# Keys and queries projected as dims by tokens in fp32 and rotated across partitions, in a decoder layer on eight cores

## The chip, the cores and the metric

One Trainium2 chip, all eight cores. Each core computes two of the sixteen sequences and shares nothing with the others. The time is that of the slowest core, in microseconds (us) on the device; the rows shown are of the core that was slowest in the profiled execution (core 7).

## What is computed

A decoder layer: each of its three parts normalises x (layernorm without weights) and adds its result to x. Only the first part is touched. It is self-attention over 128 tokens, with 32 query heads and 8 key and value heads of 64 dims:

```
proj = layernorm(x) @ W_qkv                      # 256 -> 32*64 queries, 8*64 keys, 8*64 values
q, k = rope(q), rope(k)                          # x1*cos + x2*sin, -x1*sin + x2*cos
attn = softmax([where(mask, -inf, q k^T / 8), sink])[..., :-1]
x   += (attn @ v) @ W_out
```

x1 and x2 are the first and the last 32 dims of a head. Of the 32 angles only 16 differ from zero, so half of the dims pass through unrotated. The second part is attention to a latent context of 128 tokens, whose weights are folded together in the kernel, and the third is a layer of 8 experts.

## The kernel before

**Units.** The work is cut into 12 units: n = 0 to 3 are the self-attention of the core's first sequence (batch 0), n = 4 to 7 that of its second (batch 1), n = 8 to 11 the latent attention. A self unit has 8 query heads. For each: scores on TensorE (`scores`, L496), masked maxima on VectorE (`peaks`, L946), exponentials on ScalarE (L1235), the division by their sum on GpSimd (`normalise`, L1417), transposition of the weights (L421), the product with the values (L532), its split in two halves of fp32r for an exact product, and the output projection (`project_out`, L428, L430, L438). The sequence of work is written out by hand for each engine, in a loop over n in which unit n's scores stand beside unit n-2's transposition and unit n-3's values. Into the same loop are put pieces of weight folding for the second part (lists MID, EARLY, LATE: g, b, at, a, n, cq).

**Projections.** `PROJ` lists six banks of 512 columns: k, q0 to q3, v. For batch 0 each is two fp32 matmuls, with the tokens as the stationary side (`project`, L461), so that the result has tokens on the partitions. ScalarE and VectorE meanwhile split each block of weights in a high and a low half of fp32r (`split`, L1177 and L892), and batch 1 uses the halves in six matmuls (L428, L434, L438). Where each is made is set by `self_inputs` (L66): k, q0 and q1 of batch 0 ahead of the loop, q2 and q3 in round 0, v in round 1, and batch 1's in rounds 2 to 5.

**Rotation.** Of each projected k or q, ScalarE copies the unrotated dims with the layernorm's scale (`take_plain`, L1203), VectorE multiplies the others by cos and sin (`rotate`, L915, two instructions), and VectorE (for k and q0 of batch 0, L926) or GpSimd (for all else, L1426) adds. TensorE then transposes the result in four steps (`turn_qk`, L478, recorded as L421) and ScalarE copies it from the bank (`take_qk`, L1209, L1214). That is done ten times.

**Banks and queues.** Two PSUM banks `proj_ps` go in turn to all that is projected or folded (`BANKS`), and two `turn_ps` to all that is transposed (`TURNS`); a user of a bank waits until the one two places ahead has been read. All transfers are issued by SyncE in one order: x, the identity, the weights in 512 KB chunks through six `stage` buffers, constants, and then chunks whose buffer has to come free, or whose place in SBUF has. Its waits stand in that order: w_out's chunks for the split and the projection of the first weights, `wq` for projections of batch 1, `wo` for the second fold g.

Of the kernel before, what the change touches and what calls it, by code (L numbers as in the profile page):

```python
# [31 lines left out]
P = 128  # L32
D = 256
DC = D // P
# [11 lines left out]
WARM = (0, 0)  # L46

PROJ = ["k", "q0", "q1", "q2", "q3", "v"]
ROPED = ["k", "q0", "q1", "q2", "q3"]
NPROJ, NROPE = len(PROJ), len(ROPED)  # L50

ROPE_BUF = {"k": 0, "q0": 1, "q1": 2, "q2": 0, "q3": 2}
ROPE_BEFORE = {"k": 3 - NROPE, "q0": 1 - NROPE, "q1": 4 - NROPE, "q2": 0, "q3": 2}
# [3 lines left out]

# [6 lines left out]
def self_inputs(n):  # L66

    b, u = divmod(n, SU)
    own = lambda *what: [(b, w) for w in what]
    next_ = lambda *what: [(b + 1, w) for w in what if b + 1 < NB]  # L70
    if n >= SELF:
        return [], [], []
    return [(own("q2", "q3") if b == 0 else own("q2"), own("q2"), own("q1")),
            (own("v") if b == 0 else own("q3", "v"), own("q3"), own("q2")),
            (next_("k", "q0"), next_("k", "q0"), own("q3")),
            (next_("q1"), next_("q1"), next_("k", "q0"))][u]

TURNS = [("ln", 0), ("k", 0), ("q0", 0)]  # L80

BANKS = [("proj", 0, s) for s in range(3)]
# [6 lines left out]
for _n in range(10):  # L89
    _made, _, _turned = self_inputs(_n)  # L90
    _qk = [(_w, _b) for _b, _w in _turned] + ([("ln", 1)] if _n == 1 else [])
    _weights = [("p0", _n - 2), ("p1", _n - 2)] if _n >= 2 else []
    TURNS += _weights + _qk if _n == 3 else _qk + _weights
    TURNS += {5: [("kv", 0)], 7: [("ln", 2)], 8: [("kv", 1)]}.get(_n, [])
    _banks = [("proj", _b, PROJ.index(_w)) for _b, _w in _made]
    BANKS += _banks[:1] + MID.get(_n, []) + EARLY.get(_n, []) + _banks[1:] + LATE.get(_n, [])
# [5 lines left out]
def decoder_layer(nc, x, ctx, wqkv, wout, sink, wqr_t, wkr_t, wkcq_t, wq, wkckv, wo_t, router, norm_w,  # L102
                  experts, ident, mask, rope, rope_c, tri, out):
    with ExitStack() as stack:
# [16 lines left out]
        wqkv_sb = [w[:].rearrange("p (s c n) -> p s c n", s=NPROJ, c=DC) for w in big_w]  # L121
# [20 lines left out]
        rope_sb = sb("rope_sb", [P, 2, 2, 16])  # L142
        rope_c_sb = sb("rope_c_sb", [P, 2, HD])
# [10 lines left out]
        xn_whole = sb("xn_whole", [P, DC, P])  # L154
# [13 lines left out]
        q_t = [sb(f"q_t{i}", [P, 4, P]) for i in range(2)]  # L168
        k_t = [sb(f"k_t{i}", [P, SU, P]) for i in range(2)]
# [4 lines left out]
        roped = [sb(f"roped{i}", [P, 8, 4, 16]) for i in range(3)]  # L174
        fold_b = [over("fold_b0", [P, 512], F32, "xn", 0), over("fold_b1", [P, 512], F32, "roped1", 0)]
        rot = [sb(f"rot{i}", [P, 2, 8, 2, 16]) for i in range(2)]
# [39 lines left out]
        w_hi, qkv_lo, wout_lo, expert_lo = [sem(f"w_{x}") for x in ("hi", "qkv_lo", "wout_lo", "expert_lo")]  # L216
# [5 lines left out]
        plain_out, rot_done, roped_done, qk_turned = sem("plain_out"), sem("rot_done"), sem("roped_done"), sem("qk_turned")  # L222
        k_ready, q_ready = sem("k_ready"), sem("q_ready")
# [38 lines left out]
        def split_lo(k):  # L262

            if k < SPLIT_OUT:
                return qkv_lo, k + 1
            return (wout_lo, k - SPLIT_OUT + 1) if k < SPLIT_FFN else (expert_lo, k - SPLIT_FFN + 1)
# [7 lines left out]
        def wait_turn_bank(pe, *item):  # L274
# [7 lines left out]
            elif kind == "k":  # L282
                pe.wait_ge(k_ready, which + 1)
            elif kind[0] == "q":
                pe.wait_ge(q_ready, SU * which + int(kind[1]) + 1)
# [9 lines left out]
        def wait_proj_bank(pe, *item):  # L295
# [5 lines left out]
            if kind == "proj" and PROJ[which] == "v":  # L301
                pe.wait_ge(v_out, BANKS[i][1] + 1)
            elif kind == "proj":
                pe.wait_ge(rot_done, NROPE * BANKS[i][1] + which + 1)
# [27 lines left out]
        def queries_of(n):  # L332
            return q_t[n % 2]
# [1222 lines left out]
```

## Time and profile before

| | us |
|---|---|
| median of 3 runs (lowest, highest) | 157.78 (157.32, 158.02) |
| the profiled execution | 159.21 |
| its span, slowest core (the eight cores) | 157.3 (153.2 to 157.3) |

The span runs from the first to the last instruction of a core. In the rows, PE is TensorE, PEld its loading of stationary operands, DVE VectorE, ACT ScalarE, POOL GpSimd, SPq SyncE's queue; L12 is line 12 of the kernel. A row of the timeline gives the start, the length, the engine, the line, the operation, what it writes and reads, and how many were merged into it; in brackets the idle time of the engine ahead of it and what ended that. TensorE's clock (PEclk) is the granted share of 2.4 GHz.

### The profile page before, as it was taken

What the parts mean: (1) busy time and instruction counts of PE and PEld (TensorE: products, weight loads), DVE (VectorE), ACT (ScalarE), POOL (GpSimd) and SP (SyncE); (2) the same over time, 40 slices, a digit from 0 to 9 for tenths busy, and PEclk for the clock granted to TensorE, in tenths of its full rate; (3) what the DMA queues carried; (4) which work ended last, traced back from release to release, by engine and by line L of the source; (5) the groups of instructions that cost most, each with busy time, mean ns of one, the idle gap of its engine ahead of it and who ended that gap; (6) DMA issues with size and microseconds to landing.
All of it is one profiled execution on the core that took longest, in us unless ns stands there. A gap on an engine that the chain in (4) does not pass through costs nothing.

```text
span 157.3 us, 2958 instructions; the slowest of 8 cores (153.2 to 157.3 us)
## 1 busy us (share of the span) xinstructions
PE 133.7 (85%) x942; PEld 97.6 (62%) x942; DVE 97.4 (62%) x423; ACT 99.9 (63%) x305; POOL 62.9 (40%) x57
## 2 busy tenths in 40 slices
PE   0139869889895999999994999999999769999993
PEld 0023453568673867667673996568687436889972
DVE  0804791987491673851969634456807998768961
ACT  3023738899869479784884298997777852262720
POOL 0003040494895725980934408295083540033000
PEclk9999987999999999999999599999999999999999
DMA  4789999990299906998000000000000000000011
GB/s 90 129 256 330 245 202 221 232 360 34 56 291 299 387 38 183 263 260 351 17 4 0 0 0 0 4 0 0 6 2 2 0 0 4 0 0 2 0 35 35
DMA packets 5552, 17.07 MB, mean 108 GB/s; under 512 B 1472, under 2 KB 2368, under 8 KB 5056
## 3 DMA queue, kind: packets, MB, share of 16 engines
q1 hardware_dynamic: 5536, 16.87, 37.8%
q8 instruction: 8, 0.13, 0.3%
q14 instruction: 8, 0.07, 0.1%
HBM read 16.61 MB, written 0.26 MB: 107 GB/s over the span
## 4 chain that ended last, share of the span: by engine, by line
PE 52%; SPq 13%; DVE 12%; DMA 9%; ACT 9%; issue 3%; ACTq 0%; DVEq 0%
DMA stage<-in_wout 9%; PE turn_ps L421 7%; PE pv_ps L532 5%; SPq L396 5%; PE score_ps L496 5%; ACT probs L1235 5%; PE proj_ps L627 5%; PE y_ps L428 4%; PE y_ps L430 3%; PE y_ps L438 3%; PE proj_ps L590 3%; DVE root_fix L813 2%; SPq L374 2%; PE proj_ps L428 2%; PE proj_ps L438 2%
## 5 line engine op out<-in xcount | busy, mean ns | idle before, releaser
L1235 ACT ACTIVATE probs<-probs,neg_peak 128x129 f32<-128x129 f32 (+1 forms) x96 | 37.2, 393 | 2.4 <-DVE neg_peak L946 2.4
L1417 POOL TENSOR_TENSOR probs<-probs,inv_sum 128x1024 f32<-128x1024 f32 (+2 forms) x14 | 22.7, 1622 | 14.8 <-DVE inv_sum L962 14.8
L1435 POOL TENSOR_TENSOR big_w_lo<-stage,big_w_hi 128x1024 fp32r<-128x1024 f32 x6 | 14.2, 2370 | 20.8 <-ACT big_w_hi L1177 20.8
L461 PE MATMUL proj_ps<-stage,xn_whole 128*128 128x512 f32 x24 | 14.8, 766 | 4.4 <-DMA stage<-in_wqkv 4.4
L1235 ACT ACTIVATION_READ_ACCUMULATOR probs<-probs,neg_peak 128x1 f32 x96 | 18.3, 191 | 0.0
L946 DVE CUSTOM_DVE_ANT_0 probs<-score_ps,mask_sb,probs 128x128 f32<-128x128 f32 x64 | 18.1, 346 | 0.0
L421 PEld LDWEIGHTS turn_ps<-ident_sb,probs 128*128 128x128 f32 x112 | 12.4, 141 | 8.7 <-issue 7.9
L421 PE MATMUL turn_ps<-ident_sb,probs 128*128 128x128 f32 x112 | 16.5, 278 | 1.1 <-POOL probs L1417 1.1
L1426 POOL TENSOR_TENSOR roped<-rot 128x128 f32<-128x128 f32 x16 | 10.7, 685 | 15.7 <-DVE rot L915 15.5
L1177 ACT ACTIVATE big_w_hi<-stage 128x1024 fp32r<-128x1024 f32 x12 | 12.6, 1052 | 3.8 <-DMA stage<-in_wqkv 3.8
L496 PE MATMUL score_ps<-k_t,q_t 64*128 64x128 f32 x192 | 13.9, 284 | 0.7 <-ACT q_t L1214 0.7
L496 PEld LDWEIGHTS score_ps<-k_t,q_t 64*128 64x128 f32 x192 | 11.7, 187 | 3.4 <-issue 2.0
L943 DVE MEMSET gate_keeper<- 128x1 f32 x24 | 1.4, 59 | 18.6 <-PE score_ps L496 18.6
L461 PEld LDWEIGHTS proj_ps<-stage,xn_whole 128*128 128x128 f32 x24 | 5.7, 255 | 11.0 <-issue 11.0
L915 DVE SCALAR_TENSOR_TENSOR rot<-proj_ps,ln_also,rope_sb 128x256 f32<-128x256 f32 x16 | 7.0, 476 | 8.9 <-ACT roped L1203 8.9
L1255 ACT ACTIVATE head_out_hi<-pv_ps 128x512 fp32r<-128x512 f32 x12 | 7.1, 594 | 6.8 <-PE pv_ps L532 6.7
L1435 POOL TENSOR_TENSOR wout_lo<-stage,wout_hi 128x1024 fp32r<-128x1024 f32 x4 | 9.5, 2374 | 4.5 <-ACT wout_hi L1177 4.5
L892 DVE TENSOR_TENSOR head_out_lo<-pv_ps,head_out_hi 128x512 fp32r<-128x512 f32 x12 | 8.2, 682 | 4.4 <-ACT head_out_hi L1255 4.4
L892 DVE TENSOR_TENSOR big_w_lo<-stage,big_w_hi 128x1024 fp32r<-128x1024 f32 x6 | 8.1, 1357 | 3.7 <-ACT big_w_hi L1177 3.7
L1214 ACT ACTIVATE q_t<-turn_ps 128x512 f32<-128x512 f32 x8 | 4.7, 592 | 6.9 <-PE turn_ps L421 6.8
L421 PE MATMUL turn_ps<-ident_sb,roped 128*128 128x128 f32 x40 | 6.9, 298 | 2.1 <-POOL roped L1426 1.8
L532 PE MATMUL pv_ps<-probs_t,v_n 128*64 128x512 f32 x32 | 8.6, 617 | 0.0
(160 smaller groups left out, 309.3 us busy)
## 6 DMA issues: line engine op xcount, KB each, us to landing
stage<-in_wqkv SPq DMA_DIRECT2D x6, 512.0 KB, 8.8
stage<-in_experts SPq DMA_DIRECT2D x6, 512.0 KB, 12.8
stage<-in_wout SPq DMA_DIRECT2D x4, 512.0 KB, 12.9
wq_sb<-in_wq SPq DMA_DIRECT2D x2, 1024.0 KB, 6.8
wo_sb<-in_wo_t SPq DMA_DIRECT2D x1, 2048.0 KB, 12.2
wkcq_sb<-in_wkcq_t SPq DMA_DIRECT2D x2, 768.0 KB, 19.8
wqr_sb<-in_wqr_t SPq DMA_DIRECT2D x1, 768.0 KB, 15.3
wkr_sb<-in_wkr_t SPq DMA_DIRECT2D x1, 512.0 KB, 22.1
```

The lines of the kernel that those rows point to most:

```text
L421: return nc.tensor.transpose(dst, src, ident_sb[:])
L428: nc.tensor.matmul(ps, left[0], right[0], start=start and i == 0, stop=False)
L461: last = nc.tensor.matmul(proj_bank("proj", b, seq)[:], xn_whole[:, c, :], chunk[:, c, :], start=c == 0, stop=c == DC - 1)
L496: last = nc.tensor.matmul(score_ps[j][:, m * P:(m + 1) * P], queries_of(n)[rows_j, m, :], k_t[b][rows_j, u, :], start=True, stop=True)
L532: last = nc.tensor.matmul(pv_ps[j * HD:(j + 1) * HD, :], values, probs_t[j][:], start=True, stop=True)
L892: return nc.vector.tensor_tensor(dst, whole, hi.bitcast(F32), ALU.subtract)
L946: last = nc.vector.tensor_tensor_reduce(out=rows[buf][:, h, 1:P + 1], in0=score_ps[half][:, i * P:(i + 1) * P], in1=(mask_sb if masked els ...
L1177: nc.scalar.activation(split_place(k)[0], place, ACT.Copy).then_inc(w_hi, 1)
L1235: last = nc.scalar.activation(rows[buf][:, h, 0:count], rows[buf][:, h, 1:1 + count], ACT.Exp, bias=neg_peak[:, buf, h:h + 1], scale=-1.0, ...
L1417: nc.gpsimd.tensor_tensor(probs[n % 4][:, heads, :], probs[n % 4][:, heads, :], inv_sum[:, n % 4, heads][:, :, None].to_broadcast([P, coun ...
L1426: last = nc.gpsimd.tensor_tensor(dst[:, :, t, :], rot[i % 2][:, 0, :, t, :], rot[i % 2][:, 1, :, 1 - t, :], ALU.add)
L1435: nc.gpsimd.tensor_tensor(lo, landing(k)[0], hi.bitcast(F32), ALU.subtract)\
```

## The change

Keys and queries are now projected with the weights as the stationary side and the tokens of both batches (256 columns) as the moving one, so that they come out as dims by tokens, as the scores want them. Nothing is transposed afterwards and nothing of these weights is split: all of it is plain fp32. To rotate in this layout, the dims that belong together must sit on neighbouring partitions, so ScalarE copies each weight chunk with its dims interleaved (`pair_dims`), and a shuffle of partitions on VectorE swaps the neighbours. The work is cut in ten pieces (k and each q, two halves of 4 heads' dims, both batches). The tables of cos and sin are transposed and multiplied by the layernorm's scale once. Batch 0's half of a piece is finished by VectorE, batch 1's by GpSimd. k, q0 and v of batch 0 are made ahead of the loop, q1 and v of batch 1 in round 0, q2 in round 1, q3 in round 2, and none later.

```diff
-PROJ = ["k", "q0", "q1", "q2", "q3", "v"]
+PROJ = ["k", "q0", "v", "q1", "q2", "q3"]
+FIRST_PIECES = [("k", 0), ("k", 1), ("q0", 0), ("q0", 1), ("v", 0)]
+UNIT_PIECES = {0: [("q1", 0), ("q1", 1), ("v", 1)], 1: [("q2", 0), ("q2", 1)], 2: [("q3", 0), ("q3", 1)]}
+PARTNER = [row ^ 1 for row in range(32)]
...
# SyncE
-                if k >= NSTAGE:
+                if NSTAGE <= k < NSTAGE + NPROJ:
+                    what = PROJ[k - NSTAGE]
+                    sp.wait_ge(*((projected, piece_number("v", 1)) if what == "v" else (paired, pairings(what, 1))))
+                elif k >= NSTAGE:
                     sp.wait_ge(*split_lo(k - NSTAGE))
-                    if k - NSTAGE < NPROJ:
-                        sp.wait_ge(projected, k - NSTAGE + 1)
...
+            sp.dma_start(rope_sb[:], rope).then_inc(ld_rope, 16)
             sp.dma_start(ident_sb[:], ident).then_inc(ld_ident, 16)
-            load_chunk(0, wqkv[:, 0])
-            sp.dma_start(rope_sb[:], rope).then_inc(ld_rope, 16)
+            halves = [w.rearrange("p (c h n) -> p h c n", c=DC, h=2) for w in (landing(0)[0], wqkv[:, 0])]
+            for half in range(2):
+                sp.dma_start(halves[0][:, half], halves[1][:, half])\
+                    .then_inc((ld_first_half, ld_stage[0])[half], 16)
...
-            sp.wait_ge(projected, NPROJ + PROJ.index("q0") + 1)
+            sp.wait_ge(projected, piece_number("q3", 1))
             sp.dma_start(wq_sb[:, 0:8], wq[:, 0:8]).then_inc(ld_wq[0], 16)
...
-            sp.wait_ge(projected, NPROJ + PROJ.index("q2") + 1)
             sp.dma_start(wq_sb[:, 8:16], wq[:, 8:16]).then_inc(ld_wq[1], 16)
# TensorE
+            def project(what, half, between=nothing):
                 seq = PROJ.index(what)
+                wait_proj_bank(pe, "proj", what, half)
+                pe.wait_ge(paired, pairings(what, half))
+                chunk = paired_w[:, ROPED.index(what)].rearrange("p c m j e a -> p c m (j e a)")
+                for m in range(2):
                     for c in range(DC):
+                        last = nc.tensor.matmul(proj_bank("proj", what, half)[:, m * NB * P:(m + 1) * NB * P],
+                                                chunk[:, c, 2 * half + m],
+                                                xn_whole[:, c].rearrange("p b t -> p (b t)"),
+                                                start=c == 0, stop=c == DC - 1)
+                    if m == 0:
+                        between()
+                last.then_inc(projected, 1)
...
             def scores(n):
-                    pe.wait_ge(q_ready, n + 1)
-                    if u == 0:
-                        pe.wait_ge(k_ready, b + 1)
+                    pe.wait_ge(roped[b], roped_piece(f"q{u}", 1) + 1)
...
+            for b in range(NB):
+                turn_norm(b)
+            turn_rope()
+            pe.wait_ge(xn_t_ready, NB)
+            for what, which in FIRST_PIECES:
+                if (what, which) == ("k", 0):
+                    project(what, which, turn_scales)
+                else:
+                    make(what, which)
             for n in range(10):
                 scores(n)
                 if n == 8:
                     project_out(4)
                 if n >= 3:
                     weigh_values(n - 3)
+                for what, which in UNIT_PIECES.get(n, []):
+                    make(what, which)
                 if n >= 2:
                     turn_weights(n - 2, MID.get(n, ()) if n < 9 else ())
...
# VectorE
+                nc.vector.tensor_copy(rs_wide, ln_rs[0][:, :, 0:1].to_broadcast([P, NB, P])).then_inc(rs_ready, 1)
...
+            def scale_rope():
+                dve.wait_ge(rope_turned_out, 1)
+                dve.wait_ge(rs_turned, 1)
+                scales = turn_bank("rs", 0)[:, 0:NB * P].rearrange("p (b t) -> p b t", b=NB)
+                nc.vector.tensor_tensor(scaled_rope[:], scales[:, None].to_broadcast([P, 2, NB, P]),
+                                        rope_t[:, :, None].to_broadcast([P, 2, NB, P]), ALU.mult)\
+                    .then_inc(rope_scaled, 1)
+
+            def rope_piece(what, half):
+                i = roped_piece(what, half)
+                bank = proj_bank("proj", what, half)[:].rearrange("p (m b t) -> p m b t", m=2, b=NB)
+                swap, into = partner[i % 2], roped_into(what, half)
+                dve.wait_ge(projected, piece_number(what, half))
+                if i == 0:
+                    dve.wait_ge(rope_scaled, 1)
                 if i >= 2:
+                    for b in range(NB):
+                        dve.wait_ge(roped[b], i - 1)
+                nc.vector.stream_shuffle(swap[:], bank, PARTNER).then_inc(swapped, 1)
+                nc.vector.tensor_tensor(into, bank, scaled_rope[:, 0][:, None].to_broadcast([P, 2, NB, P]), ALU.mult)\
+                    .then_inc(cos_done, 1)
+                dve.wait_ge(swapped, i + 1)
+                nc.vector.tensor_tensor(swap[:, :, 0], swap[:, :, 0],
+                                        scaled_rope[:, 1, 0][:, None].to_broadcast([P, 2, P]), ALU.mult)\
+                    .then_inc(sin_done[0], 1)
+                dve.wait_ge(cos_done, i + 1)
+                dve.wait_ge(sin_done[0], i + 1)
+                nc.vector.tensor_tensor(into[:, :, 0], into[:, :, 0], swap[:, :, 0], ALU.add).then_inc(roped[0], 1)
...
             for n in range(10):
                 peaks(n, middle=[lambda: take_heads(6)] if n == 9 else ())
...
+                for what, half in UNIT_PIECES.get(n, []):
+                    if what != "v":
+                        rope_piece(what, half)
                 if n >= 2 and n not in (3, 7, 9):
                     take_weights(n - 2)
# ScalarE
+            def pair_dims(what, halves=(slice(0, 4),)):
+                place, loaded = landing(PROJ.index(what))
+                for heads in halves:
+                    act.wait_ge(*(loaded if heads.stop == 4 else (ld_first_half, 16)))
+                    for c in range(DC) if len(halves) == 2 else (slice(0, DC),):
+                        src = place.rearrange("p (c m j a e) -> p c m j e a", c=DC, m=4, j=2, a=2)[:, c, heads]
+                        last = nc.scalar.activation(paired_w[:, ROPED.index(what), c, heads], src, ACT.Copy)
+                    last.then_inc(paired, 1)
...
+            for k in range(NB):
+                take_tokens(k)
+            act.wait_ge(rope_turned, 1)
+            nc.scalar.activation(flat(rope_t), turn_bank("rope", 0)[:, 0:2 * P], ACT.Copy).then_inc(rope_turned_out, 1)
+            pair_dims("k", (slice(0, 2), slice(2, 4)))
+            pair_dims("q0")
+            take_values(0)
+            pair_dims("q1")
...
                 def between():
+                    if n == 0:
+                        take_values(1)
+                    if n < 2:
+                        pair_dims(f"q{n + 2}")
# GpSimd
+            def rope_piece(what, half):
+                i = roped_piece(what, half)
+                swap, into = partner[i % 2], roped_into(what, half)
+                pool.wait_ge(swapped, i + 1)
+                nc.gpsimd.tensor_tensor(swap[:, :, 1], swap[:, :, 1],
+                                        scaled_rope[:, 1, 1][:, None].to_broadcast([P, 2, P]), ALU.mult)\
+                    .then_inc(sin_done[1], 1)
+                pool.wait_ge(cos_done, i + 1)
+                pool.wait_ge(sin_done[1], i + 1)
+                nc.gpsimd.tensor_tensor(into[:, :, 1], into[:, :, 1], swap[:, :, 1], ALU.add).then_inc(roped[1], 1)
...
             for n in range(12):
                 if n:
                     normalise(n - 1)
+                for what, half in UNIT_PIECES.get(n, []):
+                    if what != "v":
+                        rope_piece(what, half)
```

The interleaved weights (`paired_w`) and the rotated queries of all units (`q_both`) lie where the split weights lay; `wq` and the experts, which come there later, wait for the last projection and for the scores that read the queries. `split` by VectorE, `take_plain`, `rotate`, `turn_qk` and `take_qk` are gone, and so is batch 1's late layernorm transposition: both batches' tokens are transposed and copied at the start.

## Rows read from the trace of the kernel before

**Rows 1.** The page: engines over the whole span.

```profile
PE 133.7 (85%) x942; PEld 97.6 (62%) x942; DVE 97.4 (62%) x423; ACT 99.9 (63%) x305; POOL 62.9 (40%) x57
```

**Rows 2.** The chain of waits: where the first sequence's attention ends.

```profile
79.31 0.49 PE y_ps L438 x4
79.82 0.44 DVE X L856
```

**Rows 3.** Timeline of PE, 9.5 to 34 and 34 to 113 us: the scores of units 0 and 3.

```profile
19.96 1.16 PE L496 MATMUL score_ps<-k_t,q_t 64*128 64x128 f32 x16 [0.69 <-ACT q_t L1214]
...
42.96 1.16 PE L496 MATMUL score_ps<-k_t,q_t 64*128 64x128 f32 x16
```

**Rows 4.** Busy time by stretch (us and instructions; clock, DMA share, GB/s last).

```profile
54.00:62.00 8.00, 8.00 (x62) 5.75 (x62) 4.50 (x23) 5.77 (x22) 4.25 (x4) 1.00 0.35 123
62.00:73.00 11.00, 10.96 (x79) 7.37 (x77) 5.19 (x24) 7.29 (x23) 7.08 (x10) 1.00 0.98 294
```

**Rows 5.** Timeline of PE in rounds 3 and 4: transpositions and a projection of batch 1.

```profile
51.50 1.16 PE L578 MATMUL proj_ps<-wkr_sb,fold_g 128*128 128x128 f32 x8 [1.65 <-DVE rot L915]
...
55.09 0.66 PE L421 MATMUL turn_ps<-ident_sb,roped 128*128 128x128 f32 x4
55.68 1.08 PE L532 MATMUL pv_ps<-probs_t,v_n 128*64 128x512 f32 x4
56.69 0.73 PE L428 MATMUL proj_ps<-big_w_hi,xn_t_hi 128*128 128x512 f32 x2
...
58.19 1.04 PE L421 MATMUL turn_ps<-ident_sb,probs 128*128 128x128 f32 x8
```

**Rows 6.** Timeline of the start: ScalarE's copies and TensorE's fp32 projections.

```profile
6.05 0.38 ACT L1182 ACTIVATE xn_whole<-turn_ps 128x256 f32<-128x256 f32 x1 [3.84 <-PE turn_ps L421]
10.28 1.06 ACT L1177 ACTIVATE big_w_hi<-stage 128x1024 fp32r<-128x1024 f32 x1 [3.85 <-DMA stage<-in_wqkv]
10.40 6.22 PE L461 MATMUL proj_ps<-stage,xn_whole 128*128 128x512 f32 x8 [4.38 <-DMA stage<-in_wqkv]
16.89 1.88 PE L461 MATMUL proj_ps<-stage,xn_whole 128*128 128x512 f32 x4
```

**Rows 7.** DVE's and POOL's groups by form (busy us, mean ns).

```profile
L979 DVE COPY probs_t<-turn_ps 128x512 f32<-128x512 f32 x7 | 4.6, 671 | 1.1 <-PE turn_ps L421 1.1
...
L892 DVE TENSOR_TENSOR head_out_lo<-pv_ps,head_out_hi 128x512 fp32r<-128x512 f32 x12 | 8.2, 682 | 4.4 <-ACT head_out_hi L1255 4.4
...
L969 DVE TENSOR_TENSOR probs<-probs,inv_sum 128x256 f32<-128x256 f32 x1 | 0.4, 412 | 0.0
...
L1417 POOL TENSOR_TENSOR probs<-probs,inv_sum 128x256 f32<-128x256 f32 x1 | 0.6, 612 | 0.6 <-DVE inv_sum L962 0.6
```

**Rows 8.** Timeline, 22 to 48 us: DVE and POOL side by side.

```profile
31.85 1.90 POOL L1417 TENSOR_TENSOR probs<-probs,inv_sum 128x1024 f32<-128x1024 f32 x1 [2.15 <-DVE inv_sum L962]
...
32.77 2.06 DVE L892 TENSOR_TENSOR big_w_lo<-stage,big_w_hi 128x1024 fp32r<-128x1024 f32 x1
...
33.71 1.85 POOL L1426 TENSOR_TENSOR roped<-rot 128x128 f32<-128x128 f32 x2
...
41.99 0.87 POOL L1426 TENSOR_TENSOR roped<-rot 128x128 f32<-128x128 f32 x2
```

**Rows 9.** Timeline: from the scores of round 1 to the end of its maxima.

```profile
28.06 1.16 PE L496 MATMUL score_ps<-k_t,q_t 64*128 64x128 f32 x16
...
31.58 0.19 DVE L962 RECIPROCAL inv_sum<-row_sum 128x8 f32<-128x8 f32 x1
```

**Rows 10.** A gap of PE and the granted clock behind it (columns as in rows 4).

```profile
22.40 1.12 PE L421 MATMUL turn_ps<-ident_sb,roped 128*128 128x128 f32 x4 [1.28 <-POOL roped L1426]
...
22.00:23.00 1.00, 0.60 (x3) 0.60 (x4) 1.00 (x10) 0.00 (x0) 0.34 (x1) 0.67 1.01 217
23.00:24.00 1.00, 1.00 (x4) 0.65 (x3) 0.80 (x6) 0.45 (x1) 0.00 (x0) 0.50 1.08 233
```

**Rows 11.** SyncE's queue: the wait ahead of the second half of wq (us, times, longest).

```profile
SPq L406 <- PE proj_ps L438: 14.5, 1, 14.5
```

More of the change, by code:

```diff
@@ L63 @@
 EXPERT_STEP = {5: [0], 6: [1], 7: [2], 8: [3], 10: [4, 5]}
[L66 to L82, printed above, removed]
+TURNS = [("ln", 0), ("ln", 1), ("rope", 0), ("rs", 0)]
+BANKS = [("proj", *piece) for piece in FIRST_PIECES]
 MID = {3: [("b", 0)], 5: [("at", 1)], 6: [("a", 1)], 7: [("a", 3)], 8: [("n", 0)], 9: [("n", 2)]}
@@ L322, in latent_query_bank, with pairings, roped_piece, piece_number @@
             return score_ps[0] if i == CU else proj_bank("cq", i)
-        def proj_scale(b, what):
-            return ln_also[0][:, b:b + 1] if what[0] == "q" else ln_rs[0][:, b, 0:1]
+        def pairings(what, half):
+            return half + 1 if what == "k" else ROPED.index(what) + 2
+        def roped_piece(what, half):
+            return 2 * ROPED.index(what) + half
+        def piece_number(what, which):
+            return PIECES.index((what, which)) + 1
+        def roped_into(what, half):
+            into = k_both if what == "k" else q_both[:, int(what[1])]
+            return into[:, :, 2 * half:2 * half + 2, :].rearrange("p b m t -> p m b t")
         def norm_bank(k):
@@ new lines, in project, with project_values @@
+                last.then_inc(projected, 1)
+            def project_values(b):
+                seq = PROJ.index("v")
+                wait_proj_bank(pe, "proj", "v", b)
+                place, loaded = landing(seq)
+                pe.wait_ge(*loaded)
+                chunk = place.rearrange("p (c n) -> p c n", c=DC)
+                for c in range(DC):
+                    last = nc.tensor.matmul(proj_bank("proj", "v", b)[:], xn_whole[:, c, b, :], chunk[:, c, :],
+                                            start=c == 0, stop=c == DC - 1)
+                last.then_inc(projected, 1)
@@ L481, in scores, with make @@
+            def make(what, which):
+                if what == "v":
+                    project_values(which)
+                else:
+                    project(what, which)
             def scores(n):
@@ L730, in _ @@
                     fold_outputs(2)
-                for b, what in turned if n == 3 else ():
-                    turn_qk(b, what)
-                for b, what in made if n == 3 else ():
-                    project(b, what)
                 for piece, i in EARLY.get(n, ()):
@@ L1351, in between @@
                             fold_at_out(i)
-                for b, what in turned if n != 3 else ():
-                    take_qk(b, what)
-                if n == 1:
-                    take_tokens(1)
                 if n >= 3:
@@ L1469, in _ @@
                 place_sinks(u)
-            pool.wait_ge(roped_done, 2)
-            add_rotated(0, "q1")
+            for what, half in FIRST_PIECES:
+                if what != "v":
+                    rope_piece(what, half)
             for n in range(12):
@@ L1474, in _ @@
                     normalise(n - 1)
-                for b, what in self_inputs(n)[1]:
-                    add_rotated(b, what)
+                for what, half in UNIT_PIECES.get(n, []):
+                    if what != "v":
+                        rope_piece(what, half)
                 if n in OUT_STEP:
```

253 lines of the change are left out of this document (73 added, 180 removed).

## The prediction

> **What bounds the kernel now.** The page first: TensorE is busy for 85% of the span, no other engine above 63% [rows 1]. That is an average, so next comes the chain of waits. Every later stage hangs on one event, the end of the first sequence's output projection at 79.80 us, which VectorE's residual awaits [rows 2]. So what the change is worth is what it does to that moment. The way there has two parts, divided by the scores of unit 3: 0 to 42.96 us (with unit 0's scores at 19.96) and from there 36.8 us more [rows 3]. The stretches show the second part limited by TensorE: busy 8.00 of 8 us and 10.96 of 11 [rows 4]. In the first part no engine is full; there a chain through TensorE, VectorE and ScalarE sets the pace. The change takes work from the second part and puts it into the first.
>
> **What it takes away, rounds 3 to 6.** A projection of batch 1 holds TensorE from 56.69 to 58.19, 1.50 us, and a transposition of q from 55.09 to 55.68, 0.59 us [rows 5]. The rounds lose four projections (q1, q2, q3, v: 6.0 us) and five transpositions (k, q0 to q3: about 2.8 us). Round 3 also loses its stalls, the longest 1.65 us, spent waiting for VectorE's rotation [rows 5], with shorter ones some 2.0 us. Together 10.8. What is late next is ScalarE, between the folds of round 5: it has exponentials, a fold's copy and a weight copy ahead of the fold that waits for the bank. I put 1.3 us of new idle time there, an estimate from its busy 7.29 of 11 us [rows 4] of which the change takes only some 3. Net **-9.5 us** (ends -10.8 and -7).
>
> **What it does to the start.** Each piece is four fp32 matmuls of 256 columns. Columns times matmuls are those of two matmuls of 512, which took 1.88 us for one projection, pipelined about 1.7, and 3.1 on average in the first 6.22 us [rows 6], where they run at half that speed. k's first half now comes with a transfer of 256 KB, not 512, but ScalarE must interleave it in two copies near the 0.38 of a 128x256 one. The whole chunk was there at 10.28 [rows 6]; I take 8.4 for the half (ends 7.5 and 10.0), so TensorE starts at 9.3 in place of 10.40 and ends the piece at about 13.0, the transposed scales (0.3) included. The start's other new work costs nothing on the path: the second batch's transposition and copy, the tables' transposition and copies, GpSimd's two fills and two copies and the scales' broadcast all fit between 5 and 8 us, under the wait for that chunk; without that cover they would cost some 1 to 2 us.
>
> From then on VectorE sets the pace. A piece costs it a shuffle of 128x512 out of PSUM (nearest: a copy of that shape, 0.67), a product with one side in PSUM (0.68), and a product and a sum of 128x256 within SBUF (0.41 alone, of which 0.07 overlaps its neighbour) [rows 7]. Starts lie 0.07 closer than lengths where nothing depends; the sum is 0.60 + 0.62 + 0.36 + 0.36, near 2.0 us. The Trainium skill ("VectorE: DVE Perf Modes", the perf-mode tier table) gives a shuffle of 2048 columns 2400 ns; an estimate from it is 0.60 us for 512, and by it the piece would be 0.07 shorter, the ten pieces 0.7.
>
> But GpSimd works on the other half at the same moments: a product and a sum at 0.61 each [rows 7], both reading SBUF. The trace shows what this does. VectorE's subtraction with both inputs in SBUF took 2.06 us where it began at 32.77 under GpSimd's product, which ran to 33.75; the rest, 1.08, is about its normal length, 1.22. GpSimd's two sums behind it took 1.85 from 33.71, where two take 0.87 when alone [rows 8]. So one waits until the other is done, and who waited goes next. In a piece: GpSimd's product starts when the shuffle ends and holds VectorE's product by some 0.1; GpSimd's sum then stands waiting while that runs and goes ahead of VectorE's sum, 0.6. A piece costs **2.6 us** (ends 2.0, no collision, and 2.9). The Trainium skill ("SBUF — State Buffer", Who interferes with whom) says the same of a VectorE instruction with two SBUF inputs, and that one with a single SBUF input is free of it. By that rule shuffle, cosine product and maxima are not slowed; were they too, a piece would be near 3.2.
>
> Four pieces come before unit 0's scores: 13.1 + 4 x 2.6 = 23.5 against 19.96 [rows 3], **+3.5 us** (ends 0 and +5). TensorE's later pieces (2.4, then 1.7 each) stay ahead of that.
>
> **Rounds 0 to 2.** Now the chain is strictly serial: scores need the last piece of their q, and on VectorE those pieces stand behind the maxima of the unit before. From the scores' start to the end of the maxima is 31.58 - 28.06 = 3.5 us [rows 9]. Round 0: 3.6 + 2 x 2.6 + 0.1 = 8.9. In rounds 1 and 2 the reciprocal of the sums (0.19) comes in between and releases GpSimd's 1.90 us division [rows 8], whose tail holds VectorE's product by 0.7: 9.8 each. Sum 28.5 against the 23.0 from 19.96 to 42.96 [rows 3]: **+5.5 us** (ends +1, without collisions, and +7.5). The split (1.22 each) and two-step rotation that VectorE loses were in the 23.0.
>
> ScalarE gives up splits, copies of unrotated dims and of q (five 1.06 us pairings take their place) and stays behind VectorE. In round 0 its exponentials' second half waits for v of batch 1, to about 31 us; nobody needs them before VectorE's reciprocal at 37. SyncE: the tables now go ahead of the identity and the first chunk takes two issues; at under half a us each they end before the 5 us at which the identity is first used. W_out's third chunk waits for v of batch 1, with all of wq behind it, then for q3's last piece near 47.5, seven us later than now; but the 14.5 us wait [rows 11] goes, and 5 MB at 294 GB/s [rows 4] are there by 66.5, ahead of the third fold's need at 70.8. Priced at nothing; if that margin of 4 us is gone, the fold waits.
>
> **TensorE's clock.** Serial rounds leave TensorE idle 2.1 to 2.7 us ahead of each unit's scores, four times. A gap of 1.28 us was followed by a granted clock of 0.67 and 0.50, that is 1.2 GHz, from 22.4 on [rows 10]; one of 1.65 us was not followed by it visibly [rows 5]. At 1.2 GHz the scores take 1.1 us longer, or the next projection arrives late by as much. Four gaps, half of them hit, 1.25 us each: **+2.5 us** (ends 0 and +6).
>
> **Sum.** +3.5 + 5.5 + 2.5 - 9.5 = +2.0 us at the residual of 79.82. Beyond it the program is the same, and what else could hold it (w_out's halves, the folds, the experts' weights) is in time. The profiled execution took 159.21, its span of 157.3 and 1.9 around it, so it would take 161.2; it stands 1.4 above the median, and 157.78 + 2.0 gives **159.8 us**.
>
> **Rivals.** *Faster, GpSimd does not delay VectorE* (its sum comes too late to be ahead, or the pieces are shorter than their parts): pieces of 2.0, no held product: 10 x 0.6 + 1.4 = 7.4 off, and with shorter gaps half of the clock's price too. 157.8 + 2.0 - 7.4 - 1.2 = 151.2; if part remains, up to 155. For it speaks that the collision needs GpSimd's sum within about 0.4 us of its product; against it the 2.06 us row. It decides where a piece costs under 2.4. *No difference*: collisions as priced, but the clock stays up through the gaps, as behind the 1.65 us one: 157.3. *Slower still*: the clock falls at every gap and stays down into the full rounds, +5 or 6 in place of 2.5, 162 to 164. *The late transfers*: the second half of wq comes after the fold needs it; each us late moves round 5 by one, 161 to 163; it decides if the queue moves under 240 GB/s from 47.5 to 70. *Not what it says*: the fp32 pieces could cost TensorE more than 1.7 us, as each stationary load now serves half the columns. At 2.2 the ten pieces' 17 us would be 22, but hidden behind VectorE's 2.6 and showing only in the first piece: +0.5.
>
> **How the numbers follow.** Forecast 0.50, own range 157.5 to 163. Faster rival 0.22 (151 to 155). No difference 0.15. Slower still and late transfers 0.13. About 0.5% (0.8 us) is what a measurement of this kernel can tell from no change. Faster by over that: 0.22 + 0.03 of the forecast's lower end + 0.05 of the no-difference case = 0.30. Within: 0.07 + 0.06 = 0.13. Slower: 0.40 + 0.04 + 0.13 = 0.57. The range goes from 152.0 (within the faster rival) to 164.5.
>
> **What the changed profile would show.** Right: pieces starting 2.6 us apart on VectorE ahead of unit 0's scores; its sum of batch 0 held by some 0.6 while GpSimd's runs; unit 0's scores near 23.5 and unit 3's at 52 to 55; gaps over 2 us with clocks of 0.5 behind some; then scores 3 to the end of the output projection in 27 to 28 us. Wrong: pieces of 2.0 (the faster rival); over 30 us for rounds 3 to 6 (ScalarE or wq in the way); unit 0's scores below 22.

## The result, and the profile after

| | before | after |
|---|---|---|
| median of four runs each (lowest, highest), us | 157.74 (157.32, 158.02) | 164.06 (161.80, 170.22) |
| ratio of the comparable runs, 95% interval | | 1.035 (1.031 to 1.040) |
| the profiled execution; its slowest span, us | 159.21; 157.3 | 161.80; 160.0 |

The change makes the kernel slower by 3.5%, or 5.5 us: 157.8 becomes 163.3. In some executions of any version one die stands at a lower granted clock than the other (near 0.82 in the one of 170.22 us), so ratios compare only executions without that and within 1.5% of the quickest, which of after leaves two, 162.95 and a fifth of 163.33 us, and of E1 and E5 below one each, too few for a ratio.

The profiled pair alone differs by 2.6 us, the comparable runs by 5.5 (the profiled execution of after, 161.80, is not among them). That the two disagree is part of the answer, so both are followed. First the profiled execution of after (its slowest core is core 1). The timeline of VectorE and GpSimd in one piece, ahead of unit 0's scores:

```profile
16.57 0.72 DVE L927 STREAM_SHUFFLE partner<-proj_ps 128x512 f32<-128x512 f32 x1
17.20 0.67 DVE L928 TENSOR_TENSOR k_both<-proj_ps,scaled_rope 128x512 f32<-128x512 f32 x1
17.38 0.72 POOL L1401 TENSOR_TENSOR partner<-partner,scaled_rope 128x256 f32<-128x256 f32 x1 [1.02 <-DVE partner L927]
17.79 0.60 DVE L931 TENSOR_TENSOR partner<-partner,scaled_rope 128x256 f32<-128x256 f32 x1
18.25 0.72 POOL L1406 TENSOR_TENSOR k_both<-k_both,partner 128x256 f32<-128x256 f32 x1
18.49 0.77 DVE L936 TENSOR_TENSOR k_both<-k_both,partner 128x256 f32<-128x256 f32 x1
19.18 0.01 DVE L927 LOAD_MASK_SELECT partner<-proj_ps  x1
```

A piece costs VectorE 2.61 us, from 16.57 to 19.18, as priced. Its product was issued at 17.79, while GpSimd's ran to 18.10, and ended at 18.39; its sum began at 18.49 under GpSimd's, which ran to 18.97, and ended at 19.26. Both end 0.29 us behind GpSimd's, and take 0.60 and 0.77 where such an instruction takes 0.41 alone [rows 7]. VectorE is the one that is held: GpSimd's own two take 0.72 here, and 0.72 or 0.73 in E1 below, where VectorE's read one operand each from SBUF.

TensorE's timeline, the scores of units 0 to 6, and the fold that waits for wq; then VectorE's residual:

```profile
24.52 1.74 PE L518 MATMUL score_ps<-k_both,q_both 64*128 64x128 f32 x16 [1.98 <-DVE q_both L936]
...
34.62 1.62 PE L518 MATMUL score_ps<-k_both,q_both 64*128 64x128 f32 x16 [1.96 <-DVE q_both L936]
...
44.60 1.38 PE L518 MATMUL score_ps<-k_both,q_both 64*128 64x128 f32 x16 [1.64 <-DVE q_both L936]
...
55.02 1.16 PE L518 MATMUL score_ps<-k_both,q_both 64*128 64x128 f32 x16 [1.20 <-DVE q_both L936]
...
67.05 1.16 PE L518 MATMUL score_ps<-k_both,q_both 64*128 64x128 f32 x16
...
73.41 1.08 PE L612 MATMUL proj_ps<-wq_sb,fold_b 128*64 128x256 f32 x8 [1.56 <-DMA wq_sb<-in_wq]
...
76.16 1.16 PE L518 MATMUL score_ps<-k_both,q_both 64*128 64x128 f32 x16
...
82.46 0.42 DVE L862 TENSOR_TENSOR X<-y_ps,X 128x256 f32<-128x256 f32 x1 [0.80 <-PE y_ps L444]
```

Against [rows 3] and [rows 2]: unit 0's scores at 24.5 in place of 20.0, unit 3's at 55.0 in place of 43.0, the residual at 82.5 in place of 79.8. So 4.6 us were lost in the start and 7.5 in rounds 0 to 2, and 9.4 won in rounds 3 to 6: 27.44 for 36.86, though the 27.44 hold a wait of 1.6 for wq. From the residual on, 77.5 us remain in both. Scores that took 1.16 us at full clock took 1.74 and 1.62 behind gaps of nearly 2 us. The stretches show the clock there (columns as in [rows 4]):

```profile
24.00:25.00 1.00, 0.48 (x8) 0.49 (x10) 0.46 (x1) 0.42 (x1) 0.18 (x1) 0.96 0.97 238
25.00:26.00 1.00, 1.00 (x13) 0.96 (x10) 0.00 (x0) 0.00 (x0) 0.00 (x0) 0.50 1.08 242
...
27.00:28.00 1.00, 1.00 (x3) 0.79 (x3) 1.00 (x10) 0.33 (x2) 0.00 (x0) 0.50 1.06 242
28.00:29.00 1.00, 1.00 (x5) 0.86 (x4) 0.73 (x6) 1.00 (x7) 0.00 (x0) 0.84 1.00 225
```

The clock is 0.50 (1.2 GHz) for some 3 us from the scores on, though TensorE is busy again. Next, what SyncE's queue waited for (us, times, longest):

```profile
SPq L407 <- PE proj_ps L480: 18.0, 1, 18.0
```

and its issues (start and length):

```profile
51.08 0.33 SPq L407 DMA_DIRECT2D wq_sb<-in_wq  x1
51.45 0.43 SPq L378 DMA_DIRECT2D stage<-in_wout  x1
53.86 0.33 SPq L410 DMA_DIRECT2D wo_sb<-in_wo_t  x1
54.23 0.44 SPq L378 DMA_DIRECT2D stage<-in_experts  x1
54.71 0.59 SPq L412 DMA_DIRECT2D wq_sb<-in_wq  x1
```

The queue stood 18.0 us for q3's last piece; the second half of wq, issued at 54.71, is what the fold at 73.41 waited for. The page puts that transfer at the head of its chain:

```profile
DMA wq_sb<-in_wq 12%; PE proj_ps L480 9%; PE score_ps L518 6%; PE turn_ps L427 5%; PE proj_ps L649 5%; DMA stage<-in_wqkv 4%; DVE partner L927 4%; PE pv_ps L554 3%; PE y_ps L434 3%; ACT probs L1221 3%; DVE partner L931 3%; PE y_ps L436 2%; DVE root_fix L819 2%; PE y_ps L444 2%; DVE q_both L928 2%
```

The other cores, each read from its own timeline (us; the clock is the mean one over the round that ends at that unit's scores):

```
            scores 0   scores 3   residual   clock in rounds 0, 1, 2   wait for wq
before      17.9-20.0  39.3-43.0  76.2-79.8  0.79 in round 0 of four   none
after       22.9-24.5  52.2-55.0  78.8-82.5  0.83 in two or three      0, or 0.4, 1.0, 1.6, 1.8
                                             on seven of the eight
```

### The profile page after: what moved, and what is told of

It is laid out like the page before. It is cut to its first block, busy times and chain, and to the rows that moved or that the text cites. A ratio compares the mean times of both kernels' runs of the same rounds, so it can differ in the third digit from the quotient of the medians.

```text
span 160.0 us, 2943 instructions; the slowest of 8 cores (155.8 to 160.0 us)
## 1 busy us (share of the span) xinstructions
PE 134.8 (84%) x934; PEld 103.3 (65%) x934; DVE 107.4 (67%) x443; ACT 91.6 (57%) x288; POOL 67.3 (42%) x65
## 4 chain that ended last, share of the span: by engine, by line
PE 49%; DVE 22%; DMA 16%; ACT 6%; issue 4%; SPq 1%; DVEq 0%
DMA wq_sb<-in_wq 12%; PE proj_ps L480 9%; PE score_ps L518 6%; PE turn_ps L427 5%; PE proj_ps L649 5%; DMA stage<-in_wqkv 4%; DVE partner L927 4%; PE pv_ps L554 3%; PE y_ps L434 3%; ACT probs L1221 3%; DVE partner L931 3%; PE y_ps L436 2%; DVE root_fix L819 2%; PE y_ps L444 2%; DVE q_both L928 2%
## 5 line engine op out<-in xcount | busy, mean ns | idle before, releaser
L1392 POOL TENSOR_TENSOR probs<-probs,inv_sum 128x1024 f32<-128x1024 f32 (+2 forms) x14 | 22.7, 1623 | 16.8 <-DVE inv_sum L970 16.8
L480 PE MATMUL proj_ps<-xn_whole,paired_w 128*128 128x256 f32 x80 | 24.6, 472 | 2.4 <-ACT paired_w L1192 2.2
L480 PEld LDWEIGHTS proj_ps<-xn_whole,paired_w 128*128 128x128 f32 x80 | 18.9, 245 | 7.0 <-issue 3.8
L518 PE MATMUL score_ps<-k_both,q_both 64*128 64x128 f32 x128 | 10.6, 311 | 6.8 <-DVE q_both L936 6.8
L951 DVE MEMSET gate_keeper<- 128x1 f32 x24 | 1.4, 59 | 21.1 <-PE score_ps L518 21.0
L518 PEld LDWEIGHTS score_ps<-k_both,q_both 64*128 64x128 f32 x128 | 8.7, 207 | 9.5 <-DVE q_both L936 8.9
L1401 POOL TENSOR_TENSOR partner<-partner,scaled_rope 128x256 f32<-128x256 f32 x10 | 7.4, 744 | 12.7 <-DVE partner L927 12.7
L1199 ACT ACTIVATE v_n<-proj_ps,ln_rs 128x512 f32<-128x512 f32 x2 | 1.4, 687 | 13.7 <-PE proj_ps L495 13.7
L1235 ACT ACTIVATE probs_t<-turn_ps 128x512 f32<-128x512 f32 x11 | 6.5, 590 | 3.9 <-PE turn_ps L427 3.8
L434 PE MATMUL y_ps<-wout_hi,head_out_hi 128*128 128x256 f32 x32 | 8.6, 301 | 0.0
L427 PE MATMUL turn_ps<-ident_sb,xn 128*128 128x128 f32 x8 | 2.0, 364 | 7.6 <-DVE xn L834 7.6
L1426 POOL TENSOR_TENSOR probs<-probs 128x512 f32<-128x512 f32 x2 | 2.6, 1298 | 13.3 <-ACT probs L1290 13.3
```

Source lines behind the costliest of these rows:

```text
L427: return nc.tensor.transpose(dst, src, ident_sb[:])
L434: nc.tensor.matmul(ps, left[0], right[0], start=start and i == 0, stop=False)
L480: last = nc.tensor.matmul(proj_bank("proj", what, half)[:, m * NB * P:(m + 1) * NB * P], chunk[:, c, 2 * half + m], xn_whole[:, c].rearran ...
L518: last = nc.tensor.matmul(score_ps[j][:, m * P:(m + 1) * P], queries_of(n)[rows_j, m, :], k_t[b][rows_j, u, :], start=True, stop=True)
L1392: nc.gpsimd.tensor_tensor(probs[n % 4][:, heads, :], probs[n % 4][:, heads, :], inv_sum[:, n % 4, heads][:, :, None].to_broadcast([P, coun ...
L1401: nc.gpsimd.tensor_tensor(swap[:, :, 1], swap[:, :, 1], scaled_rope[:, 1, 1][:, None].to_broadcast([P, 2, P]), ALU.mult)\
```

## The experiments

The theory: VectorE and GpSimd collide in each piece (0.5 us), which makes rounds 0 to 2 long and TensorE idle ahead of each unit's scores; the clock falls behind these gaps; and wq comes late. The main rival: serial rounds alone are the loss, and clock and wq are symptoms that give nothing back. L936 and the like shift by a few lines between kernels.

**E1, no collision.** Batch 0's sine table is made in a PSUM bank that is free until the first output projection, and VectorE's product goes there, so its product and its sum read one operand from SBUF each. The rotation gives the same result.

```diff
-                nc.vector.tensor_tensor(swap[:, :, 0], swap[:, :, 0],
-                                        scaled_rope[:, 1, 0][:, None].to_broadcast([P, 2, P]), ALU.mult)
+                product = y_ps[:, 256:512].rearrange("p (m t) -> p m t", m=2)
+                nc.vector.tensor_tensor(product, swap[:, :, 0],
+                                        y_ps[:, 0:P][:, None].to_broadcast([P, 2, P]), ALU.mult)
...
-                nc.vector.tensor_tensor(into[:, :, 0], into[:, :, 0], swap[:, :, 0], ALU.add)
+                nc.vector.tensor_tensor(into[:, :, 0], into[:, :, 0], product, ALU.add)
```

> The changed kernel (163.3) with one thing altered: VectorE's sine table for batch 0 and its product lie in PSUM (the bank of y, free until round 3), so that its product and sum read only one operand from SBUF. Same work. Theory 1 (VectorE and GpSimd wait for each other in every piece, 0.6 us of VectorE's 2.61 per piece, and the division holds a product in rounds 1 and 2): pieces start 2.05 to 2.15 us apart, unit 0's scores come 1.5 to 2 us earlier (near 22), unit 3's 5 to 6.5 earlier (near 48 instead of 52 to 55), the time falls to 156 to 158.5. Theory 2 (a piece is 2.6 because its four instructions are that long): pieces stay at 2.5 or more, PSUM access adds some 0.1, time 163 to 164. Theory 3 (the clock decides, not the pieces): pieces shorter, but the clock still falls in two of three rounds; then the gain stays under 4 us.

Core 1's timeline, VectorE's last piece ahead of unit 0's scores, and TensorE's scores; then core 3's fold:

```profile
18.82 0.73 DVE L929 STREAM_SHUFFLE partner<-proj_ps 128x512 f32<-128x512 f32 x1
19.44 0.68 DVE L930 TENSOR_TENSOR q_both<-proj_ps,scaled_rope 128x512 f32<-128x512 f32 x1
20.04 0.42 DVE L934 TENSOR_TENSOR y_ps<-partner,y_ps 128x256 f32<-128x256 f32 x1
20.56 0.42 DVE L939 TENSOR_TENSOR q_both<-q_both,y_ps 128x256 f32<-128x256 f32 x1
...
21.04 1.16 PE L518 MATMUL score_ps<-k_both,q_both 64*128 64x128 f32 x16 [0.94 <-DVE q_both L939]
...
44.81 1.16 PE L518 MATMUL score_ps<-k_both,q_both 64*128 64x128 f32 x16 [0.37 <-DVE q_both L939]
...
67.93 1.98 PE L612 MATMUL proj_ps<-wq_sb,fold_b 128*64 128x256 f32 x8 [3.78 <-DMA wq_sb<-in_wq]
```

A piece falls from 2.61 to 2.08 us, product and sum at 0.42 each beside GpSimd's 0.73. Every round takes 7.9 or 8.0. With that the gap ahead of the scores is 0.94, not 1.98, and the clock is 1.00 in rounds 0 to 2 of all eight cores. Seven cores end their span at 146.5 to 150.4 us; core 3 comes to its first scores last (23.5 us), waits 3.8 us for wq, ends at 156.9, and sets the time of this execution, 158.7. Behind that wait its clock falls to 0.50 as well (68 to 71 us): its round 5 takes 12.6 us where an undisturbed one takes 7.6, so a wait of 3.8 costs 5.0. So what is won in the rounds the late transfer takes back: the fold comes sooner, and the transfer doesn't.

**E2, TensorE kept busy.** Eight fp32 matmuls of zeros into a bank that is free then, ahead of the scores of units 0 to 3. It removes the gap, not what causes it.

```diff
+                if n < SU:
+                    pe.wait_ge(swapped, roped_piece(f"q{u}", 1) + 1)
+                    for _ in range(8):
+                        nc.tensor.matmul(pv_ps[:, 0:128], no_mask[:], no_mask[:], start=True, stop=True)
                 if n < SELF:
                     pe.wait_ge(roped[b], roped_piece(f"q{u}", 1) + 1)
```

> The changed kernel with 8 more fp32 matmuls of 128x128 zeros ahead of each of the scores of units 0 to 3, into a bank that nothing uses then, started when the last shuffle of that round is done, so that they fill the gap in which TensorE waits for VectorE. If the granted clock falls because of those gaps: clock 1.00 between the scores of units 0 and 3 on nearly all cores (0.83 in two of three rounds now), rounds 0 to 2 shorter by 1 to 2 us in all, unit 3's scores 1 to 2 us earlier, time 160 to 161.5, and less scatter between cores and executions. If the clock falls for another reason (the serial work itself, power): clocks as now, time 163 to 165.

Median 160.56 us, ratio 1.016 (1.008 to 1.025), from two comparable executions, against after's 1.035. Core 6's timeline (TensorE):

```profile
20.92 2.05 PE L511 MATMUL pv_ps<-no_mask 128*128 128x128 f32 x16
22.90 1.16 PE L522 MATMUL score_ps<-k_both,q_both 64*128 64x128 f32 x16
...
31.84 1.16 PE L522 MATMUL score_ps<-k_both,q_both 64*128 64x128 f32 x16
...
41.37 1.16 PE L522 MATMUL score_ps<-k_both,q_both 64*128 64x128 f32 x16
...
50.93 1.16 PE L522 MATMUL score_ps<-k_both,q_both 64*128 64x128 f32 x16
```

The rounds are 8.9, 9.5 and 9.6 on this core and alike on the others, the clock 1.00 everywhere in them. The same pieces, the same collisions, and 28.0 us in place of 29.0 to 30.6 (29.6 in the middle): the clock behind the gaps costs the rounds 1.0 to 2.6 us, and the kernel some 3 us (1.9%).

**E3, wq earlier.** Its halves are issued when q0's and q2's last pieces have been projected (the interleaved weights below them have been read then), the second ahead of `wo`.

```diff
-            sp.wait_ge(projected, piece_number("q3", 1))
+            sp.wait_ge(projected, piece_number("q0", 1))
             sp.dma_start(wq_sb[:, 0:8], wq[:, 0:8]).then_inc(ld_wq[0], 16)
             load_chunk(SPLIT_OUT + 3, wout[:, 3])
+            sp.wait_ge(projected, piece_number("q2", 1))
+            sp.dma_start(wq_sb[:, 8:16], wq[:, 8:16]).then_inc(ld_wq[1], 16)
             sp.wait_ge(g_done, 2)
             sp.dma_start(wo_sb[:], wo_t).then_inc(ld_wo, 16)
             load_expert(0)
-            sp.dma_start(wq_sb[:, 8:16], wq[:, 8:16]).then_inc(ld_wq[1], 16)
```

> The changed kernel with wq's two halves issued as soon as the interleaved weights under them are used (after q0's and q2's last pieces), and the second half ahead of wo. If the late second half costs the end: the 1.56 us wait of the third fold goes, cores that had it (9.1 us from unit 5's to unit 6's scores) come to 7.6, time 161.7 to 162.5. If the slowest core is set by the clock alone: no difference within 0.4 us of 163.3.

Median 160.74, ratio 1.017 (1.011 to 1.024), again from two executions. On core 1 (TensorE's timeline) the third fold stands at once behind its neighbours:

```profile
66.34 1.16 PE L519 MATMUL score_ps<-k_both,q_both 64*128 64x128 f32 x16
...
71.24 1.08 PE L613 MATMUL proj_ps<-wq_sb,fold_b 128*64 128x256 f32 x8
...
73.98 1.16 PE L519 MATMUL score_ps<-k_both,q_both 64*128 64x128 f32 x16
```

From scores 5 to 6 every core takes 7.6 us; after took 7.6 to 9.3. The clock still falls in rounds 0 to 2. So both suspects are causes by themselves, near 3 us each. E3 takes away two waits of the queue at once, the one for q3's last piece and, for the second half, the one in front of `wo`; which of them made wq late is not separated.

**E4, all three.** Meant as E2 and E3 together; the kernel that ran also held E1's alteration, against its expectation, and is read as all three.

> Fill-in matmuls and early wq together in the changed kernel, pieces unaltered. Theory (prediction's sum without its clock term: +3.5 + 5.5 - 9.5 against the kernel before, about -0.5): 157 to 159, equal to the kernel before within 1%. If rounds 3 to 6 gain less than 9.5 us or the collisions cost more than priced: 160 or more.

Ratio 1.003 (0.999 to 1.007). The rounds are 8.6, 8.9 and 9.5: the filling matmuls take 2 us and the gap is down to 0.94, so that they hold up the scores which they were to serve (E1's rounds: 7.9).

**E5, GpSimd out.** GpSimd's product and sum are cut to one element. Batch 1's rotation is left out.

```diff
-                nc.gpsimd.tensor_tensor(swap[:, :, 1], swap[:, :, 1],
-                                        scaled_rope[:, 1, 1][:, None].to_broadcast([P, 2, P]), ALU.mult)
+                nc.gpsimd.tensor_tensor(swap[:, 0:1, 1, 0:1], swap[:, 0:1, 1, 0:1],
+                                        scaled_rope[:, 1, 1, 0:1][:, None], ALU.mult)
```

> The changed kernel with GpSimd's product and sum in each piece cut to one element per partition. It leaves out the rotation of keys and queries of batch 1. VectorE's instructions are those of the changed kernel, both operands in SBUF. Port theory: without GpSimd reading, a piece is 0.60 + 0.62 + two of 0.35 to 0.45 = 2.0 us (2.61 now), rounds 0 about 7.8, rounds 1 and 2 up to 0.5 longer where the division still holds a product (8.0 to 8.4); unit 3's scores near 46 to 47. If instead the memory of operands made them long (0.6 and 0.77 alone too), pieces stay 2.6.

The piece falls to 2.08 here as well, which names GpSimd as the collision's other side. The division by the sums still collides: core 1's timeline, a product of VectorE under it and one beside nothing:

```profile
33.66 1.90 POOL L1392 TENSOR_TENSOR probs<-probs,inv_sum 128x1024 f32<-128x1024 f32 x1 [4.33 <-DVE inv_sum L970]
...
34.72 1.12 DVE L931 TENSOR_TENSOR partner<-partner,scaled_rope 128x256 f32<-128x256 f32 x1
...
37.52 0.41 DVE L931 TENSOR_TENSOR partner<-partner,scaled_rope 128x256 f32<-128x256 f32 x1
```

1.12 for 0.41: 0.7 us a round, the term that the prediction had, and the reason why rounds 1 and 2 are 8.6 here and 7.9 in E1. The four executions took 154.5 to 158.4 us; in the profiled one five cores wait for wq, up to 4.1 us.

**E6, no collision and wq earlier** (the edits of E1 and E3 together).

> Operands in PSUM (as in the first experiment) and wq issued early (as in the third), no fill-in matmuls. Theory: the first experiment's cores ended their first sequence at 72.6 but one waited 3.8 us for wq; with wq early all eight end it at 70.5 to 72.5, five to seven us before the kernel before does (76.2 to 79.8). Time 150 to 153, faster than both kernels by 3 to 5%. Rival: what was waited for is w_out or wo next, or the clock in rounds 5 to 7, then 154 to 157.

Median 153.26, ratio 0.970 (0.967 to 0.974): faster than both kernels. TensorE's timeline on its slowest core, 5:

```profile
22.42 1.16 PE L519 MATMUL score_ps<-k_both,q_both 64*128 64x128 f32 x16 [0.94 <-DVE q_both L940]
...
46.19 1.16 PE L519 MATMUL score_ps<-k_both,q_both 64*128 64x128 f32 x16 [0.37 <-DVE q_both L940]
...
65.89 1.16 PE L519 MATMUL score_ps<-k_both,q_both 64*128 64x128 f32 x16
```

The residual comes at 70.4 to 72.3 on the eight cores, where after has 78.8 to 82.5.

**E7, E2 and E3 with the collisions kept.**

> Fill-in matmuls and early wq, pieces as in the changed kernel, with the collisions (the combination that the fourth experiment was written down as; the kernel that ran there also had the operands in PSUM). Rounds 8.9, 9.5, 9.5 as in the second experiment, rounds 3 to 6 near 25.5; against it (160.0 to 161.1) the wait for wq goes on the cores that have it: 158.5 to 160, still 0.5 to 1.5% over the kernel before: what collisions cost beyond the gain of rounds 3 to 6.

Median 159.22, ratio 1.007 (1.004 to 1.011), a small loss that is clear of the noise; rounds of 8.9, 9.5, 9.5, residual at 77.5 to 79.0. E7 is the change as the sum had it without its clock term, with the matmuls of zeros besides.

**E8, the first chunk whole** (one execution).

```diff
-            for half in range(2):
-                sp.dma_start(halves[0][:, half], halves[1][:, half])\
-                    .then_inc((ld_first_half, ld_stage[0])[half], 16)
+            load_chunk(0, wqkv[:, 0])
...
-                    act.wait_ge(*(loaded if heads.stop == 4 else (ld_first_half, 16)))
+                    act.wait_ge(*loaded)
```

> The changed kernel with the first chunk of weights in one transfer of 512 KB, as before. If the split brings what the prediction took (8.4 in place of 10.3): ScalarE's first interleaving starts 1 to 2 us later and unit 0's scores with it (24.5 to 25.5). If halves land no earlier: first interleaving within 0.4 us of 8.75, scores near 23.6.

ScalarE's first interleaving began at 8.3 to 10.1 us on the eight cores; in the changed kernel it begins at 7.7 to 8.8. 163.37 us. The half's 8.4 was priced right, but the split brings about 1 us at the start, not the 1.9 from 10.28 to 8.4: core 7's 10.28 [rows 6] was the latest of the eight before, where the same copy begins at 8.4 to 10.3.

The ratios beside the mean over the comparable executions of the eight cores' spans, of the slowest of the eight and of the granted clock:

```
                       ratio   mean core  slowest  clock   executions
before                 1       154.3      156.1    0.982   23
after                  1.035   158.6      161.3    0.958    2
E2 busy                1.016   156.3      158.7    0.979    2
E3 wq                  1.017   157.0      158.9    0.958    2
E7 both                1.007   155.8      157.4    0.983    8
E6 no collision, wq    0.970   149.3      151.3    0.985    6
```

## Why the prediction was right and where it was wrong

**Direction right, the collision right in its sum.** Slower was the likelier side. A piece cost 2.61 (priced 2.6, 2.0 without the collision; E1 and E5 give 2.08). That the two meet so well is in part luck: VectorE's product lost 0.18 us where 0.1 was priced, its sum 0.35 where 0.6 was, since GpSimd's sum did not stand waiting as the prediction had it, and the rest of the piece was 0.08 dearer. The faster rival, that GpSimd doesn't delay VectorE, fell all the same. E6 is what that rival would have been worth, once wq is in time: 153.3 us, inside its 151 to 155. The Trainium skill ("SBUF — State Buffer", Who interferes with whom) has the rule by which E1 was built: outside the 2-port perf modes a VectorE instruction with at most one SBUF input does not contend with GpSimd, one with two does while GpSimd reads SBUF. The trace agrees: 0.42 beside GpSimd with one operand in PSUM, 0.60 and 0.77 with both in SBUF.

**The terms, on the slowest core of the profiled pair.** Start: +4.6 for +3.5; VectorE's first shuffle began at 13.95, not 13.1, since TensorE began at 9.73, not 9.3, and a piece takes it 1.97 us, not 1.7 (later ones hide that). Core 1 was the latest of the eight, the others 0.5 to 1.6 us earlier. Rounds 0 to 2 with the clock: 30.5 us where 28.5 and part of the 2.5 stood. At full clock they take 28.0 (E2, E7), so 2.5 of the 30.5 is the clock: that term had its size by luck and not for its reason, which was four gaps, half of them hit, at 1.25 each. In truth a fall costs 0.5 to 1.2 us a round, less than 1.25, and comes two or three times in three on seven of the cores, more than half the time. Rounds 3 to 6: −9.4 for −9.5, and of it 1.6 is wq; where wq is in time they took 25.9 to 26.1 on all cores of E3, E6 and E7 but one, so the 1.3 us of new idle time were hardly there. On this pair the terms make +2.6 for the +2.0 forecast, and the profiled time came to 161.8, for 161.2.

**What failed, first: "Priced at nothing; if that margin of 4 us is gone, the fold waits."** It was gone. q3's last piece let the queue go at 51.08 on core 1, not near 47.5; the transfers behind it then crept at 87 GB/s up to 54, since `wo` waited for its fold until 53.86; and the 5.2 MB up to and with wq's second half were there at 73.3, not at 66.5: an average of 235 GB/s from 51.08 on, in place of 294. The rate itself was nearly as priced, 274 to 351 GB/s in the stretches from 54 on, with chunks issued behind wq in it; the time went into the late release (3.6 us) and the 3 us at 87 GB/s (some 2 us). The margin of 4.3 us became a wait of 1.6 (E1's core 3: 3.8). Taking it away gives 2.8 us alone (E3) and 1.4 beside E2, where the two intervals overlap: that, 1.4 to 2.8 us, is what this term would have added to the sum. It stood among the rivals (161 to 163), but as a case of its own, not as a term.

**Second: "it stands 1.4 above the median".** The sum was made on core 7 of an execution of 159.21, and its difference was then taken to the median, as if the kernel after would stand 1.4 lower there too. But what was slow on core 7 lay in the stretches that the change replaces. It came to its first scores last (19.96, where the middle of the eight had 18.5) and had the longest rounds 0 to 2, with one of the clock falls (23.0, the others 21.1 to 22.7); rounds 3 to 6 took 36.9 on every core. The new start and rounds (23.5, 28.5 and the clock's 2.5) were priced afresh and hold little of that, so 1.4 came off the forecast that was mostly not in it. E7 speaks for this reading: its residuals, 77.5 to 79.0, all lie before the 79.3 of the sum without clock and wq (79.8 - 0.5), as if it were faster, and yet it is 1.2 us slower than before. The slowest span of the profiled execution of before, 157.3, is 1.2 above the mean slowest, 156.1. After's profiled execution erred the other way, 1.2 to 1.5 below its comparable ones: their slowest cores stood at a clock of 0.946 and 0.947, core 1 here at 0.957, one fall more.

Together: against the median of before the sum without its clock term was -0.5 and E7 measured +1.2, a miss of 1.7, for which the baseline's 1.4 would leave 0.3. From E7 to after there are 4.3 us, clock and wq in one, where 2.5 was priced, a miss of 1.8. The two are the 3.5 us that the forecast was short; the baseline's part follows from sums and was not tried by a run of its own. Why clock and wq give more one at a time (3.0 and 2.8) than both at once (4.3) is not shown; that the slowest of eight sets the time, and each of them moves a different core to that place, is my reading of the waits (cores 1, 5) and the clocks (cores 3, 7), no experiment.

**The rivals.** *No difference* had the right condition and the wrong price: with the clock up (E2) the kernel is still 1.6% slower. *Slower still* put 162 to 164 on falls at every gap; the time is there, but E3 and E7 give wq a part of it. *The late transfers* had this mechanism and nearly the time, 161 to 163; it shared a chance of 0.13 with the one before. *Not what it says*: TensorE's pieces at 1.97 lie between the 1.7 priced and the rival's 2.2, and cost what it said, a part of a us in the start.

## What to carry to other kernels

Where VectorE and GpSimd finish two halves of one tile at the same moments, look at where VectorE's operands lie: one of them, or the product between two steps, placed in PSUM took 0.53 us off each of ten pieces here and halved the gaps behind which TensorE's clock fell. A step moved forward in time takes its weights' place in memory with it: compute when the queue that waits for that place is let go, and by how much the stages behind it have come closer, and look at the transfer's worst core. And do the sum on a middle core as well as on the slowest one of a single execution; what differs between the two need not be an offset that both kernels share.

## What the runs showed of the hardware

In the changed kernel gaps of 1.6 to 2.0 us ahead of the scores of units 0 to 2 were followed by 1.2 GHz in most rounds (on each core at least once), in E5 gaps of 1.63 on two cores of eight, in E1 and E6 gaps of 0.94 in none, without any matmuls of zeros. The length of a gap alone does not decide: one of 2.5 us on core 4 was followed by no fall, and in round 5 waits for wq of up to 2.5 us were followed by no fall (after, E8), those of 2.7 to 4.1 by one each (E1's core 3, four cores of E5). GpSimd's 128x256 product and sum took 0.73 us here, beside a busy and beside a waiting VectorE, where the division's of that shape had 0.61 [rows 7]; the broadcast table and the strided halves are the visible difference, and weren't tried apart. One 128x512 partition shuffle out of PSUM took 0.73, its successor starting 0.62 behind it; the prediction's estimates of 0.67 and 0.60 for its length lie below.
